# Loads, small vector steps and two basis products re-ordered in the first stages of a graph layer, attention and expert kernel

### Which function is being tuned?

```python
def rgcn(x, row, col, edge_type, basis, att, gate_w, root, bias):   # 625 nodes x 512, 10,000 edges, 2 relations
    w = einsum('rb,bio->rio', att, basis)                           # 30 bases of 512 x 512
    msgs = [(sigmoid(x[col] @ gate_w[r]))[:, None] * x[col] @ w[r] for r in range(2)]
    agg = segment_sum(where(edge_type == 0, msgs[0], msgs[1]), row)
    return agg + x @ root + bias
def gnn(x): return rgcn(relu(rgcn(x, ..., basis1, ...)), ..., basis2, ...)

def mix(x):                                                         # kernel attention, M = 256 features
    k, q, v = split(ln(x, g1, be1) @ Wkqv + bkqv, 3)
    feat = lambda a: exp(a @ w.T - sum(a * a) / 2) / 16
    kp, qp = feat(k), feat(q)
    y = (qp @ (v.T @ kp).T) / (qp @ sum(kp) + 1e-8)
    y = v + (y @ Wo + bo)
    return y + gelu(ln(y, g2, be2) @ W1 + b1) @ W2 + b2

xn = ln(x)
x = x + gnn(xn) + mix(xn)
x = x + ffn(ln(x))          # a shared expert and two banks of 8 experts, top-1 routed
```

### What was edited?

Five re-orderings; no arithmetic is added or taken away. The first two basis parts are loaded by SyncE's queue after x, no longer by ScalarE's queue at the start; the k weights and the six broadcast bias rows are loaded ahead of part 8, no longer after parts 11 and 32. PE folds parts 0 and 1 after the first window, with part 2, no longer before it, and DVE makes the weights for them (`sel_att`) after its first window. ACT and DVE split the transposed w one step earlier and DVE makes k's low half after window 4, no longer after 6. POOL adds two bias rows ahead of the split of q, no longer after that of W1, and adds bias to y ahead of the split of W2, no longer after it.

```diff
--- before.py
+++ after.py
@@ -416,12 +416,16 @@
                 at += E
             for a, b in ROWS:
                 sp.dma_start(xa[a:b, :, :], x.rearrange("(t p) n -> p t n", p=TP)[a:b]).then_inc(x_in, 16)
-            for i in range(2, 4):
+            for i in range(4):
                 load_part(i)
             sp.dma_start(w_nat[:, :, :], w.rearrange("(t p) n -> p t n", p=128)).then_inc(w_in, 16)
             for i in range(4, 8):
                 load_part(i)
-            piece_after = {11: "k", 24: "q", 27: "v", 30: "Wo", 34: "W1", 40: "W2", 50: "root1", 62: "root2"}
+            load_piece("k")
+            for n, a in enumerate((bias1, bias2, bkqv[2 * D:3 * D], bo, b2, bs2)):
+                sp.dma_start(bias_row[:, n, :], a.partition_broadcast(128)).then_inc(smalls_in, 16)
+
+            piece_after = {24: "q", 27: "v", 30: "Wo", 34: "W1", 40: "W2", 50: "root1", 62: "root2"}
             chunk = 0
             for i in range(8, PARTS):
                 load_part(i)
@@ -429,9 +433,6 @@
                 while chunk < 2 * CHUNKS and i >= min(NG * chunk + (12 if NG * chunk + 12 <= WIDE else 9), PARTS - 1):
                     store_chunk(chunk)
                     chunk += 1
-                if i == 32:
-                    for n, a in enumerate((bias1, bias2, bkqv[2 * D:3 * D], bo, b2, bs2)):
-                        sp.dma_start(bias_row[:, n, :], a.partition_broadcast(128)).then_inc(smalls_in, 16)
                 if i == 39:
                     read_relations(0)
                 if i in piece_after:
@@ -562,17 +563,17 @@
             split("k")
             pool.wait_ge(count_ready, NW)
             pool.partition_all_reduce(count_max[:], count_acc[:], TP, RMAX).then_inc(count_bound, 1)
+            pool.wait_ge(smalls_in, 16 * 6)
+            own_step(pool.tensor_tensor(bias_row[:, 4, :], bias_row[:, 4, :], bias_row[:, 1, :], ALU.add))
             for name in ("q", "v", "Wo", "W1"):
                 split(name)
-            pool.wait_ge(smalls_in, 16 * 6)
-            own_step(pool.tensor_tensor(bias_row[:, 4, :], bias_row[:, 4, :], bias_row[:, 1, :], ALU.add))
 
             for t in range(NT):
                 power(t + 1, t)
-            pool.wait_ge(h2t_ready, NT)
+            for t in range(NT):
+                pool.wait_ge(yn_ready, t + 1)
+                pool.tensor_tensor(y[:, t, :], y[:, t, :], bias_row[0:TP, 4, :], ALU.add).then_inc(y_plus_b, 1)
             split("W2")
-            for t in range(NT):
-                pool.tensor_tensor(y[:, t, :], y[:, t, :], bias_row[0:TP, 4, :], ALU.add).then_inc(y_plus_b, 1)
             split("rel1_0")
             split("root1")
             split("rel1_1")
@@ -669,15 +670,6 @@
             sel_q_made = n[0]
             dve.tensor_tensor(gate_fold[:], ident[0:2 * REL, 0:REL], ident[0:2 * REL, REL:2 * REL], ALU.add).then_inc(sel_ready, 1)
             dve.tensor_tensor(router_fold[:], ident[0:4 * E, 0:2 * E], ident[0:4 * E, 2 * E:4 * E], ALU.add).then_inc(sel_ready, 1)
-            dve.wait_ge(dve_own, sel_q_made)
-            dve.wait_ge(att_col_ready, 5)
-            a = sel_att[:].rearrange("p l g r q -> p (l g r) q")
-            dve.tensor_tensor(a, att_col[:].rearrange("p l g r -> p (l g r)").unsqueeze(2).to_broadcast([128, 2 * NG * REL, QI]),
-                              sel_q[:].unsqueeze(1).to_broadcast([128, 2 * NG * REL, QI]), ALU.mult).then_inc(sel_ready, 1)
-            dve.wait_ge(gate_w_hi, 1)
-            gate_ps = ps[:, 5, 64:64 + 2 * KT * REL].rearrange("p (a r) -> p a r", r=REL)
-            gate_w = gate_hl[:].rearrange("p l t h r -> p (l t) h r")
-            dve.tensor_tensor(gate_w[:, :, 1, :], gate_ps, gate_w[:, :, 0, :].bitcast(F32), ALU.subtract).then_inc(gate_w_ready, 1)
             dve.wait_ge(bound_max, 1)
             own_step(dve.tensor_scalar(range_f[:, 1, :], bound_all[0:1, 1, :], 1.0, None, ALU.max))
             own_step(dve.tensor_scalar(range_f[:, 0, :], bound_all[0:1, 0, :], -1.0, float(ET), ALU.mult, ALU.add))
@@ -708,7 +700,18 @@
                             dve.tensor_scalar(oh_n[:, s, h, :], iota_n[:], keys[:, 0, bass.ds(at, 1)], None, ALU.is_equal)
                             last = dve.tensor_scalar(oh_m[:, s, h, :], iota_m[:, j, :], keys[:, 1, bass.ds(at, 1)], None, ALU.is_equal)
                         last.then_inc(one_hot, 1)
-                if j == 6:
+                if j == 0:
+
+                    dve.wait_ge(dve_own, sel_q_made)
+                    dve.wait_ge(att_col_ready, 5)
+                    a = sel_att[:].rearrange("p l g r q -> p (l g r) q")
+                    dve.tensor_tensor(a, att_col[:].rearrange("p l g r -> p (l g r)").unsqueeze(2).to_broadcast([128, 2 * NG * REL, QI]),
+                                      sel_q[:].unsqueeze(1).to_broadcast([128, 2 * NG * REL, QI]), ALU.mult).then_inc(sel_ready, 1)
+                    dve.wait_ge(gate_w_hi, 1)
+                    gate_ps = ps[:, 5, 64:64 + 2 * KT * REL].rearrange("p (a r) -> p a r", r=REL)
+                    gate_w = gate_hl[:].rearrange("p l t h r -> p (l t) h r")
+                    dve.tensor_tensor(gate_w[:, :, 1, :], gate_ps, gate_w[:, :, 0, :].bitcast(F32), ALU.subtract).then_inc(gate_w_ready, 1)
+                if j == 4:
                     _, p_hi, p_lo = piece("k")
                     for t in range(KT):
                         dve.wait_ge(k_hi_done, t + 1)
@@ -716,7 +719,7 @@
                     last.then_inc(split_done, 1)
                 if j >= 6:
                     rest_of_scaled(j - 6)
-                if j == 4:
+                if j == 3:
                     for c in range(2):
                         dve.wait_ge(wt_hi_done, c + 1)
                         dve.tensor_tensor(wt_lo[:, 2 * c:2 * c + 2, :], ps[:, 5 + c, :].rearrange("p (t m) -> p t m", t=2),
@@ -963,9 +966,6 @@
                     act.wait_ge(rel_out[ch % 2], 16 * (ch // 2))
                 act.activation(stag[:, ch % 2, :], ps[:, rel_bank(ch), :], ACT.Copy).then_inc(rel_evac, 1)
 
-            act.wait_ge(edges_in, 48)
-            for i in range(2):
-                act.dma_start(ring[i][:, :], basis_rows[0][0, FIRST[i] * QI:(FIRST[i] + GB) * QI]).then_inc(basis_in[i], 16)
             act.wait_ge(att_in, 32)
             for l in range(2):
                 last = act.activation(att_rep[:, l, :].rearrange("r (b q) -> r b q", q=QI),
@@ -1042,12 +1042,12 @@
             row_sums(1, xn)
             evac_relation(0)
             read_counts(2)
+            row_squares(1, xn)
+            read_counts(3)
             for c in range(2):
                 act.wait_ge(wt_t, c + 1)
                 act.activation(wt_hi[:, 2 * c:2 * c + 2, :], ps[:, 5 + c, :].rearrange("p (t m) -> p t m", t=2),
                                ACT.Copy).then_inc(wt_hi_done, 1)
-            row_squares(1, xn)
-            read_counts(3)
             evac_relation(1)
             row_scale(1, xn, xn2, xn2_ready)
             read_counts(4)
@@ -1296,8 +1296,6 @@
                 last.then_inc(xt_t, 1)
 
 
-            pe.wait_ge(sel_ready, 3)
-            relation_parts(2)
             pe.wait_ge(range_ready, 1)
             pe.wait_ge(consts_ready, 5)
             turn, all_used = pe.alloc_register("turn"), pe.alloc_register("all_used")
@@ -1323,6 +1321,8 @@
                 pe.reg_add(all_used, turn, SLOTS)
                 pe.wait_ge(group_used, pe.snap(all_used))
                 pe.sem_inc(count_mm, 1)
+                if j == 0:
+                    pe.wait_ge(sel_ready, 3)
                 if j == 2:
 
                     pe.wait_ge(w_in, 16)
@@ -1334,7 +1334,7 @@
                                 o = t * M + m * 128
                                 last = pe.transpose(ps[:, 5 + c, o:o + 128], w_nat[:, m, (2 * c + t) * 128:(2 * c + t + 1) * 128], ident[:])
                         last.then_inc(wt_t, 1)
-                relation_parts(1 if j == 0 else 2)
+                relation_parts(3 if j == 0 else 2)
                 if 4 <= j <= 8:
                     turn_xt(j - 4)
```

### Where does the old version spend its time?

One profiled execution on the slowest core, in us unless ns is written; L12 is line 12 of the kernel. 1 busy time (PEld: TensorE's weight loads), 2 busy tenths in 40 slices (PEclk: granted clock), 3 DMA queues, 4 the chain that ended last, 5 costly groups with the idle time before them and its releaser, 6 DMA issues.

```text
span 544.5 us, 7716 instructions
## 1 busy us (share of the span) xinstructions
PE 502.2 (92%) x2842; PEld 373.2 (69%) x2842; DVE 246.7 (45%) x521; ACT 179.9 (33%) x366; POOL 176.1 (32%) x175
## 2 busy tenths in 40 slices
PE   2798899989999997989999999999988999999994
PEld 1254457767656655755777777777777888888883
DVE  4689952212535364532210133200366557766643
ACT  2599863213101108202310322402455132232210
POOL 2013000280504412962259150320343335533310
PEclk9999999989999999999999999999999799999998
DMA  7999969959999789766053004000010762222003
GB/s 244 374 426 420 421 262 345 364 190 311 421 394 420 268 339 393 253 193 232 1 134 136 0 1 121 1 2 1 17 61 1 280 257 78 78 78 77 2 0 94
DMA packets 27650, 104.66 MB, mean 192 GB/s; under 512 B 4152, under 2 KB 4197, under 8 KB 18908
## 3 DMA queue, kind: packets, MB, share of 16 engines
q1 hardware_dynamic: 27324, 102.06, 50.9%
q10 hardware_dynamic: 288, 2.10, 1.0%
HBM read 98.63 MB, written 5.51 MB: 191 GB/s over the span
## 4 chain that ended last, share of the span: by engine, by line
PE 81%; DVE 7%; issue 6%; ACT 2%; POOL 2%; DVEq 1%; DMA 1%; SPq 0%; POOLq 0%
PE ps L1233 19%; PE ps L1235 18%; PE ps L1234 18%; PE ps L1257 9%; PE ps L1592 9%; PE ps L1320 4%; PE ps L1437 2%; ACT h_tmp L1021 1%; DVE oh_n L708 1%; DVE oh_m L709 1%; PE ps L1241 1%; POOL piece_lo L556 1%; PE ps L1495 1%; DMA out_dram<-final 1%; POOL piece_hi L555 1%
## 5 line engine op out<-in xcount | busy, mean ns | idle before, releaser
L1257 PE MATMUL ps<-ring,sel_att 128*32 128x512 f32 x512 | 67.8, 616 | 6.0 <-PE ps L1257 2.4
L601 POOL TENSOR_TENSOR ex_lo<-ex_raw,ex_hi 128x1024 fp32r<-128x1024 f32 x17 | 40.9, 2409 | 98.3 <-ACT ex_hi L1180 98.3
L847 DVE SCALAR_TENSOR_TENSOR u_lo<-ps,gates,u_hi 125x512 fp32r<-125x512 f32 x20 | 15.0, 750 | 94.1 <-ACT u_hi L1157 94.1
L1233 PE MATMUL ps<-piece_hi,ht_hi 128*125 128x512 f32 x140 | 56.1, 401 | 0.8 <-PE ps L1235 0.6
L1235 PE MATMUL ps<-piece_hi,ht_lo 128*125 128x512 f32 x140 | 55.1, 394 | 0.0
L1234 PE MATMUL ps<-piece_lo,ht_hi 128*125 128x512 f32 x140 | 55.1, 394 | 0.0
L555 POOL CAST piece_hi<-piece_raw 128x512 fp32r<-128x512 f32 x28 | 19.8, 708 | 93.8 <-issue 69.6
L908 DVE CAST hg_hi<-gated 128x314 fp32r<-128x314 f32 x32 | 33.5, 1047 | 32.4 <-PE ps L1235 31.8
L1235 PE MATMUL ps<-ht_hi,ex_lo 128*128 128x314 f32 x136 | 43.1, 317 | 0.0
L1233 PE MATMUL ps<-ht_hi,ex_hi 128*128 128x314 f32 x136 | 43.0, 317 | 0.0
L1234 PE MATMUL ps<-ht_lo,ex_hi 128*128 128x314 f32 x136 | 42.8, 315 | 0.0
(11 more groups left out here) (264 smaller groups left out, 1037.1 us busy)
## 6 DMA issues: line engine op xcount, KB each, us to landing
ring<-in_L_gnn_basis_dram SPq DMA_DIRECT2D x62, 1024.0 KB, 9.9
rel_dram<-stag SPq DMA_DIRECT2D x16, 256.0 KB, 8.6
w_raw<-rel_dram SPq DMA_DIRECT2D x8, 512.0 KB, 6.5
ex_raw<-in_L_ffn_W_sp_dram SPq DMA_DIRECT2D x16, 256.0 KB, 5.1
ex_raw<-in_L_ffn_W_fq_dram SPq DMA_DIRECT2D x16, 256.0 KB, 2.9
piece_raw<-in_L_mix_Wkqv_dram SPq DMA_DIRECT2D x3, 1024.0 KB, 7.9
route_all<-route_dram SPq DMA_DIRECT2D x1, 2512.0 KB, 11.2
ring<-in_L_gnn_basis_dram ACTq DMA_DIRECT2D x2, 1024.0 KB, 6.2
```

The source lines that it names most:

```text
L601: pool.tensor_tensor(lo, raw, hi.bitcast(F32), ALU.subtract).then_inc(ex_split, 1)
L847: dve.scalar_tensor_tensor(out=u_lo[l][:, t, :], in0=ps[0:TP, u_bank(i), :], scalar=gates[:, t, r:r + 1], in1=u_hi[l][:, t, :].bitcast(F32 ...
L1233: pe.matmul(target, a_hi, b_hi, start=first, stop=False, skip_group_check=skip)
L1257: last = pe.matmul(ps[32 * c:32 * c + 32, rel_bank(ch), :], sel_att[:, ch // CHUNKS, g].rearrange("p r q -> p (r q)"), ring[slot][:, c * D ...
```

### How long did it take before?

| what | us |
|---|---|
| median of 3 runs | 546.3 |
| lowest and highest run | 546.26, 547.78 |
| the profiled execution, its own time | 546.26 |
| its span in the profile | 544.5 |
| PE busy in the span | 502.2 (92%) |
| DVE busy | 246.7 (45%) |
| ACT busy | 179.9 (33%) |
| POOL busy | 176.1 (32%) |

### What was expected?

TensorE was taken to bound the kernel almost everywhere, with 92% of the span busy. Gains of 1.5 + 1 + 2 + 0.3 = 4.8 us gave 541.5 us, between 538.5 and 546.0.

### What happened to the run time?

The kernel now needs 0.62% more time.

The change made the kernel slower. Over 20 runs each, the changed kernel took 550.0 us (547.38 to 550.98) and the kernel before 546.14 us (544.61 to 549.03): a ratio of 1.0062, with a 95% interval of 1.0051 to 1.0073. Of the runs of the kernel before that were timed beside the experiments, one took 992.45 us and stands outside all comparisons.

The account below looks back on a forecast made before the run.

Parts of the forecast that it names:

- The start of the counting: Before the first window: GpSimd's maximum and the counting 3 to 4 us earlier, netting about 1.5 us gain.
- The two basis products moved behind the first window: Parts 0 and 1 folded behind window 0: cost about 2.1 us of TensorE's time, two parts of 1.07 us.
- The ring: Slower case at part 8: maximum unmoved, 2.1 us lost, bias rows delay loads about 3.7 us; 548.5 us, slower at 0.09.
- w's split: In the counting windows: VectorE's 1.28 us wt_lo, one window earlier, fits idle time; 1 us gain.
- q's split: Between k and q: bias sum ahead takes the stall, removing TensorE's 2.0 us wait for q's low half; 2 us gain.
- The additions to y: Ahead of the W2 split: take POOL off VectorE's back later; 0.3 us gain.

### Why was the prediction wrong?

The forecast was 541.5 us (538.5 to 546.0), faster; the measured time is 550.0 us against 546.14 before, a ratio of 1.0062.

**The main cause.** The sum of the forecast had nothing in it for the ring of basis parts and a gain of 1 us for the split of w, and there the change lost. After window 3 of the edge counting TensorE stood 7.2 us, until 47.36 us, for part 8 of the ring. Under that wait VectorE stood 6.0 us, until 42.29 us, for ScalarE's high half of the transposed w (wt_hi), and so began the one-hots of window 4 only at 44.44 us; with part 8 there in time, one-hots that late still kept TensorE until 47.00 us. Together with a granted clock of 0.50 afterwards (a window's products at 4.46 instead of 2.87 us) they turned a lead of 2.6 us into a lag of 6.8 us. With the bias rows loaded later alone the kernel's ratio to the one before went from 1.0062 to 1.0015, with wt_hi put back alone to 1.0041, and with both to 0.9960 (545.25 us against 547.58 on the same chip). So the order of these two things cost 5.6 us (about 1.5 us either way), more than the whole loss of 3.4 us. That neither shows its full price while the other stands is seen in the traces: projection k began 1.4 us sooner with the bias rows later, 0.5 with wt_hi put back and 3.8 with both; the ratios alone are too coarse to show it.

**The start of the counting: right, and larger.** I expected GpSimd's maximum over partitions 3 to 4 us earlier once the two early megabyte loads stood behind x. It came 4.8 us earlier (10.04 against 14.88 us), and with only these two loads put back it ran at 14.82 us. That they delay it is shown; that the delay is a code load sharing the DMA engines fits but was not seen. The two basis products moved behind the first window were forecast at 2.1 us; the lead shrank by 2.3 us (4.8 before that window, 2.5 at the next), of which the products are 1.74 (2.80 us for three parts against 1.06 for one).

**The ring: named as the way to the other side, but with the wrong condition and too small a price and chance.** I tied it to a maximum that does not move, and forecast 548.5 us. It was the reverse: the earlier the counting, the earlier part 8 is needed, and the later start of the loads takes supply away. Counted in bytes, the first 15 us moved 3.66 MB before (51, 393 and 287 GB/s over 5 us each) and 2.30 MB after (27, 147 and 285), which is 1.36 MB less; ahead of part 8 now stand 1.5 MB of bias rows and 1 MB of k as well. At 0.42 MB per us that is 9 us of transfer, and the demand came 2.6 us sooner. Against both stood the slack of the old order, some 3 us: with the bias rows alone moved up in the kernel before, 3.7 us of transfer, TensorE waited 0.38 us for part 8. By this estimate the wait is 8 to 9 us; it was 7.2. That two loads start later and that k now stands ahead could be read in the diff; I summed the bias bytes only. The bias rows alone, moved up in the old kernel, already gave 549.98 us against 546.77 (ratio 1.0043, 1.0006 to 1.0079).

The Trainium skill, page "SBUF — State Buffer", section "SBUF: two separate sides", puts the peak of the DMA ports at about 436 GB/s; this trace agrees, with 422 to 435 GB/s at a DMA share of 1.00 to 1.03 between 44 and 52 us. In the first 4 us of TensorE's wait the engines moved less, 296 and 382 GB/s at a share of 0.93. A queue at its full rate has nothing to catch up with.

**w's split: a misreading.** I counted 1 us of gain for VectorE's low half (wt_lo) moved one window earlier, into idle time, and the description of the change says that ScalarE's half moved earlier too. The diff says the opposite: ScalarE's wt_hi went behind its second pass of squares and a read of the counts. Consumer earlier and producer later gave VectorE a wait of 6.0 us, during which no one-hots were made. With wt_hi put back it was 0.6 us, and the kernel's time hardly moved (550.0 us, ratio 1.0041, 1.0014 to 1.0069), as TensorE still stood 8.1 us for part 8.

**q's split: right, and larger.** I expected 2 us from GpSimd's bias sum taking the stall ahead of q's split. The wait of TensorE for q's low half went away and the stretch from projection k to the column sums shortened from 38.69 to 35.19 us, by 3.5 us. The sum was put back in no kernel by itself, but all six profiled kernels that have it ahead of the split are free of the wait, and the two that have it behind show 2.0 and 2.7 us. The term was mis-sized because the 2.0 us wait was followed by a lower clock, which a row of the kernel before shows (2 us stretch after it: PE busy throughout, clock 0.51):

```profile
114.00:116.00 2.00, 2.00 (x10) 2.00 (x10) 0.00 (x0) 0.00 (x0) 1.85 (x3) 0.51 0.71 130
```

The next 2 us ran at 0.63, so the clock took about 1.7 us here (an estimate: 0.49 and 0.37 of 2 us). It does not always do so. In the kernel before with only the bias rows moved up the same wait was 2.70 us long, the clock stayed at 1.00, and the stretch took 37.82 us:

```profile
112.00:114.00 2.00, 0.11 (x1) 0.00 (x0) 0.65 (x4) 0.96 (x2) 1.86 (x3) 1.00 0.02 8
114.00:116.00 2.00, 1.19 (x8) 1.19 (x9) 0.00 (x0) 0.00 (x0) 1.86 (x3) 1.00 0.30 19
116.00:118.00 2.00, 2.00 (x16) 2.00 (x15) 0.00 (x0) 0.00 (x0) 1.86 (x3) 1.00 0.77 236
```

**The additions to y: wrong sign.** I counted 0.3 us of gain for moving them ahead of the split of W2. They now run for 7.67 us beside VectorE's low halves of h2, which take 1.3 to 1.75 us each instead of 0.68. The normalisation of y that stands between them (yn, with one tensor as input) took 1.48 us instead of 0.54, and TensorE waited 2.70 us for it. The stage grew from 11.70 to 13.31 us. With them put back behind the split of W2 the halves took 0.68 us again, the stage 11.70 us, and the kernel 548.25 us (ratio 1.0028, 1.0001 to 1.0055), against 550.0 us (1.0062) with the whole change. The Trainium skill, page "SBUF — State Buffer", section "SBUF: two separate sides", states that a VectorE operation with two SBUF inputs and a GpSimd operation that reads SBUF exclude each other from a shared port pair for whole instructions; the trace agrees, with 0.68 us grown to 1.68 us when the two overlap.

What stays open: the steps do not add up to a tenth of a microsecond. After the h2 stage the two profiles still differ by another 0.6 us (329.1 us to the end before, 329.7 after); in the other kernels this unchanged stretch took 327.6 to 330.5 us. What makes it vary was not followed up. Nor did the kernel with the bias rows later and wt_hi put back gain the 4.8 us of the forecast, but 2.2 us (ratio 0.9960): the additions to y are still in it, and TensorE waited 2.84 us for the one-hots of window 5, ahead of which VectorE spent 3.71 us on k's low half. Neither was undone together with the two.

### What carries over to other kernels?

When loads are re-ordered on a queue that already runs at its peak rate, write down the bytes ahead of each deadline and the time of the deadline, after the change: an earlier start downstream pulls the deadline forward and is paid for by the same queue. When a consumer is moved earlier, look for its producer in the other engine's list of the same diff. And when a wait is removed and the time hardly moves, look at what the other engines did during it: two stalls whose late results are needed at nearly the same moment (47.36 and 47.00 us here) each hide the other, so undo them in a pair before dropping either as a cause.

### What did the runs show of the hardware that I had not expected?

- Two 1 MB loads issued at 3.4 to 3.6 us delay GpSimd's first partition maximum by 4.8 us (14.82 against 10.04 us), although it reads nothing that they bring.
- A wait of TensorE can cost more than its length, but need not: in the 7.2 us without work the granted clock fell to 0.50, stayed there until about 52 us, and 20 products took 4.46 instead of 2.87 us. Around a wait of 2.0 us for q's low half it fell to 0.51. But through a wait of 1.97 us for the ring, in the kernel with both stalls undone, and one of 2.70 us for q's low half, in the kernel before with only the bias rows moved up, it stayed at 1.00.
- Additions of GpSimd beside VectorE's two-input operations stretched those from 0.68 to as much as 1.75 us, and a one-input normalisation from 0.54 to 1.48 us.
- The spread of the runs differs from kernel to kernel: with only the bias rows early, ten runs lay between 546.36 and 554.4 us, while ten of the kernel in which both stalls were undone stayed within 544.44 and 546.97 us. That a ring near its deadlines makes the spread was not tested; the kernel before, with no wait for part 8, spread from 545.14 to 550.9 us.
